# Per-engine step lists for the first and last pairs, and a first gather that does not wait for the constants

**Profiler page.** The page is one execution under the profiler, slowest core; times in us unless marked ns, Lnnn a source line. Parts: engine busy times, 40 slices in busy tenths (PEclk is TensorE's granted clock), DMA queues, the critical chain, the costliest instruction groups (busy, mean ns, idle before and its releaser), DMA issues.

```text
span 1498.0 us, 25657 instructions
## 1 busy us (share of the span) xinstructions
PE 1324.9 (88%) x8082; PEld 597.3 (40%) x8144; DVE 1101.6 (74%) x2348; ACT 762.4 (51%) x1191; POOL 653.0 (44%) x1245
## 2 busy tenths in 40 slices
PE   0355777999999999999999999999999999999988
PEld 0233343444444444435344444444443534333322
DVE  2426667887888888787888888888878887848444
ACT  0333445556464737465655646483746564453532
POOL 4457374636445463536363644536353433321000
PEclk9855788999999999999999999999999999999989
DMA  4012030302011020302030201102020202020000
GB/s 125 7 8 51 6 55 2 56 2 59 6 39 23 19 44 8 54 8 54 7 55 1 57 6 32 29 19 44 8 54 8 49 3 55 3 55 4 6 8 7
DMA packets 39908, 42.58 MB, mean 28 GB/s; under 512 B 23040, under 2 KB 33664, under 8 KB 38272
## 3 DMA queue, kind: packets, MB, share of 16 engines
q1 hardware_dynamic: 35760, 37.71, 10.8%
q0 software_dynamic: 4096, 4.20, 3.6%
HBM read 27.87 MB, written 14.02 MB: 28 GB/s over the span
## 4 chain that ended last, share of the span: by engine, by line
PE 61%; DVE 20%; issue 8%; ACT 5%; POOL 3%; DMA 1%; SPq 1%; DVEq 1%; ACTq 0%; POOLq 0%
PE psum L429 57%; DVE hh L1172 4%; DVE nm L1047 3%; PE psum L435 3%; ACT pr L796 2%; DVE xg L1165 1%; PE psum L523 1%; DVE mt L988 1%; DVE st L887 1%; DVE uT L940 1%; DVE st L889 1%; SPq L382 1%; DVE mt L1003 1%; DVE mt L1012 1%; ACT sl L832 1%
## 5 line engine op out<-in xcount | busy, mean ns | idle before, releaser
L1172 DVE TENSOR_TENSOR hh<-psum,sl 128x1024 f32<-128x1024 f32 x192 | 234.4, 1221 | 118.3 <-ACT sl L832 57.5
L832 ACT ACTIVATE sl<-psum 128x1024 f32<-128x1024 f32 x192 | 196.2, 1022 | 210.6 <-PE psum L429 196.7
L1047 DVE TENSOR_REDUCE nm<-psum 128x1 f32<-128x384 f32 (+3 forms) x352 | 210.6, 636 | 41.8 <-PE psum L429 41.5
L429 PE MATMUL psum<-xh,w 64*128 64x512 f32 x768 | 218.4, 642 | 7.5 <-DVE x L1073 4.8
L429 PE MATMUL psum<-xg,w 64*64 64x512 f32 (+1 forms) x1024 | 207.5, 618 | 4.9 <-DVE hh L1172 3.3
L796 ACT ACTIVATE pr<-psum 128x512 f32<-128x512 f32 (+1 forms) x352 | 172.4, 565 | 52.4 <-PE psum L429 51.2
L429 PE MATMUL psum<-hh,w 128*64 128x512 f32 x768 | 189.8, 601 | 0.0
L429 PE MATMUL psum<-maskb,identb 128*128 128x128 bf16 (+2 forms) x704 | 174.4, 248 | 8.8 <-issue 4.7
L1213 POOL DMA_INDIRECT x<-in_table,idxc x128 | 122.8, 959 | 41.7 <-issue 39.6
L429 PE MATMUL psum<-qs,ks 128*128 128x512 bf16 (+2 forms) x354 | 108.3, 356 | 19.0 <-DMA qs<-mscr 7.5
L429 PE MATMUL psum<-ks,qs 128*128 128x128 bf16 (+3 forms) x480 | 109.9, 302 | 11.6 <-DVE nm L1047 8.7
(11 more groups left out here) (224 smaller groups left out, 2286.1 us busy)
## 6 DMA issues: line engine op xcount, KB each, us to landing
qs<-qscr SPq DMA_DIRECT2D x32, 256.0 KB
qscr<-qp SPq DMA_DIRECT2D x16, 384.0 KB, 2.5
qs<-qscr SPq DMA_DIRECT2D x32, 128.0 KB
out<-ot SPq DMA_DIRECT2D x32, 128.0 KB, 2.0
kscr<-kp SPq DMA_DIRECT2D x16, 192.0 KB, 2.7
ks<-kscr SPq DMA_DIRECT2D x16, 192.0 KB
x<-in_table,idxc POOLq DMA_INDIRECT x128
ks<-kscr SPq DMA_DIRECT2D x16, 128.0 KB
```

The costliest lines, as they stand in the source:

```text
L429: return pe.matmul(out, lhsT, rhs, start=start, stop=stop, **k)
L832: act.activation(sl[:, u % 2, :, :], h1pair, ACT.Silu).then_inc(s["silu"], 1)
L1047: dve.tensor_reduce(out=nm[:, t, b * NH + h:b * NH + h + m], in_=sring[u % 2][:, 0:m * w].rearrange("p (h w) -> p h w", w=w), axis=AX, op= ...
L1172: tt(out=hh[:, k % 3, :, :], in0=h3pair, in1=sl[:, k % 2, :, :], op=ALU.mult).then_inc(s["hh"], 1)
```

**Timings so far.**

- time, median of 3 runs: 1499.84 us (1498.64 to 1500.05)
- profiled execution, its own time: 1499.77 us
- its span: 1498.0 us
- PE busy: 1324.9 us (88%)
- DVE busy: 1101.6 us (74%)
- ACT busy: 762.4 us (51%)
- POOL busy: 653.0 us (44%)
- mean granted clock of PE: 0.955

**Task.**

```python
h = tok(x, table)                              # gather of 64 columns
h = h + attn(layernorm(h), ...)                # mLSTM: scan over 512 steps, gates i, f, o, then an RMS norm
h = h + ffn(layernorm(h), ...)
# ffn: x += softmax(causal(q k / sqrt(16))) v @ wo     (4 heads, 2 kv heads, rope)
#      probs = softmax(rms(x) @ router); the 2 best of 8 experts, weights renormalised
#      x += sum_e weight_e * (silu(f @ w1_e) * (f @ w3_e)) @ w2_e      (all 8 experts computed)
```

**Modification.** Iterations 0 to 5 and 16 to 20 are no longer built from the fixed order: each engine has a list of (step, pair) for the part before the loop, `FILL`, and one for the part behind it, `TAIL`. Banks are taken there from strings of digits, one per step, and the waits for a bank follow from the order of TensorE's list. Where a bank's last reader at the end of the list differs from what the loop expects, TensorE waits for that reader before the loop. The loop keeps its orders and banks. The lists of `TAIL` have the steps in the order of before. GpSimd's wait for the loaded constants moves from before its first step to step m14 of pair 0; the small multiplication ahead of the gather reads `half3`, which GpSimd itself sets, and no longer `nscale`, which is loaded.

```diff
+        FILL = dict(
+            PE=("g4.0 g7.0 g8.0 g9.0 g5.0 g6.0 g15.0 m0.0 m1.0 m2.0 m4.0 m7.0 m8.0 m11.0 m9.0 m10.0 g4.1 g7.1 g8.1 "
+                "g9.1 g5.1 g6.1 g15.1 q0.0 m0.1 q1.0 q2.0 q3.0 b5.0 m1.1 m2.1 m4.1 m7.1 m8.1 m11.1 m9.1 b6.0 b8.0 "
...
+            DVE=("g1.0 g2.0 g6.0 g11.0 g13.0 g15.0 m2.0 m3.0 m4.0 m5.0 m6.0 m18.0 m19.0 g16.0 g1.1 g2.1 m9.0 m12.0 "
+                "m13.0 m14.0 g6.1 m15.0 m16.0 g11.1 g13.1 g15.1 m17.0 g16.1 q1.0 q2.0 q3.0 g1.2 m2.1 m3.1 g2.2 m4.1 "
...
+            POOL=("f0.0 g2.0 g3.0 f0.1 g15.0 m5.0 g16.0 g2.1 g3.1 m13.0 m14.0 f0.2 m16.0 g15.1 q2.0 q4.0 b38.0 b39.0 "
...
+        TAIL = dict(
+            PE=("x0.11 x1.11 a32.12 m0.14 a33.12 m1.14 b5.13 c0.11 m2.14 c1.11 m4.14 c2.11 x2.11 x3.11 d1.11 d2.11 "
...
+        FILL_BANKS = ("063420625062176412715763754765204247601523474406234633157105326060172435660424322663423047354016"
+            "0610610666666610610612234626")
...
+        CHANGED = [waits for waits, usual in zip(settle(FILL["PE"], FILL_BANKS, [[] for _ in range(8)]), at_end(FIRST - 1))
+                   if waits != usual]
...
-        def run(program, engine):
-
-            for it in range(FIRST):
-                program(it, active(it))
+        def run(body, engine, lists, steps):
+
+            for step, n in FILL[lists]:
+                body(step, n)
+            if lists == "PE":
+                for waits in CHANGED:
+                    for name, value in waits:
+                        pe.wait_ge(s[name], value)
             with engine.Fori(FIRST, NP) as it:
-                program(it, list(SKEW))
-            for it in range(NP, NP + SKEW["c"]):
-                program(it, active(it))
+                for step in steps:
+                    body(step, it - SKEW[step[0]])
+            for step, n in TAIL[lists]:
+                body(step, n)
...
-            pool.wait_ge(loaded, 16 * LOADS)
...
-                        tt(out=pad[:, 0:1], in0=nscale[:, 0:1], in1=nscale[:, 0:1], op=ALU.mult)
+                    tt(out=pad[:, 0:1], in0=half3[:, 0:1], in1=half3[:, 0:1], op=ALU.mult)
...
+                if step == "m14":
+                    if not later(n):
+                        pool.wait_ge(loaded, 16 * LOADS)
```

More of the change, by code:

```diff
@@ L226, in tower @@
             used[BANK[step]] = 100 + at
+        HOLD = dict(h0=[(2, "silu", NCH), (3, "silu", NCH)], c0=[(4, "hh", NCH), (5, "hh", NCH), (7, "moT", 1)],
+                    b6=[(0, "smax", len(MAXIMA)), (1, "smax", len(MAXIMA))],
+                    b23=[(0, "pexp", len(EXPS)), (1, "pexp", len(EXPS)), (5, "pexp", len(EXPS))], b24=[(7, "yT", 2)])
         USERS = [[] for _ in range(8)]
@@ L233, in tower @@
                     USERS[BANK[x]].append((x, READ[x]))
[L234 to L242, removed]
@@ L243, in tower @@
-            if step == "b24":
-                USERS[7].append((step, [("yT", 2)]))
+            for bank, name, k in HOLD.get(step, ()):
+                USERS[bank].append((step, [(name, k)]))
+        FILL = dict(
+            PE=("g4.0 g7.0 g8.0 g9.0 g5.0 g6.0 g15.0 m0.0 m1.0 m2.0 m4.0 m7.0 m8.0 m11.0 m9.0 m10.0 g4.1 g7.1 g8.1 "
[11 rows of a table added]
+            ACT=("g1.0 g4.0 g7.0 g8.0 g9.0 g5.0 g18.0 g17.0 g10.0 g19.0 g12.0 g14.0 m0.0 m1.0 m7.0 m8.0 g1.1 m11.0 "
[9 rows of a table added]
+            DVE=("g1.0 g2.0 g6.0 g11.0 g13.0 g15.0 m2.0 m3.0 m4.0 m5.0 m6.0 m18.0 m19.0 g16.0 g1.1 g2.1 m9.0 m12.0 "
[10 rows of a table added]
+            POOL=("f0.0 g2.0 g3.0 f0.1 g15.0 m5.0 g16.0 g2.1 g3.1 m13.0 m14.0 f0.2 m16.0 g15.1 q2.0 q4.0 b38.0 b39.0 "
[4 rows of a table added]
+            SP=("b41.0 b22.0 b41.1 b22.1 b41.2 b22.2 c23.0"),
+        )
@@ new lines, in tower @@
+        TAIL = dict(
+            PE=("x0.11 x1.11 a32.12 m0.14 a33.12 m1.14 b5.13 c0.11 m2.14 c1.11 m4.14 c2.11 x2.11 x3.11 d1.11 d2.11 "
[19 rows of a table added]
+            ACT=("b38.13 m0.14 m1.14 b39.13 b5.13 b40.13 c0.11 g1.15 c1.11 b41.13 c2.11 c3.11 g4.15 a34.12 c4.11 g7.15 "
[10 rows of a table added]
+            DVE=("g1.15 x0.11 x1.11 a32.12 a33.12 c0.11 m2.14 g2.15 c1.11 m3.14 m4.14 m5.14 x2.11 c2.11 x3.11 x4.11 "
[14 rows of a table added]
+            POOL=("b38.13 b39.13 b40.13 b41.13 g2.15 g3.15 m5.14 b42.13 a37.12 a38.12 m13.14 m14.14 m16.14 g15.15 "
+                "g16.15 q2.14 m17.14 q4.14 b38.14 b39.14 b40.14 b41.14 m5.15 b42.14 a37.13 a38.13 m13.15 m14.15 "
+                "m16.15 q2.15 m17.15 q4.15 b38.15 b39.15 b40.15 b41.15 b42.15 a37.14 a38.14 a37.15 a38.15"),
+            SP=("b41.13 b22.13 c23.11 b41.14 b22.14 c23.12 b41.15 b22.15 c23.13 c23.14 c23.15"),
+        )
@@ new lines, in tower @@
+        FILL_BANKS = ("063420625062176412715763754765204247601523474406234633157105326060172435660424322663423047354016"
+            "0610610666666610610612234626")
+        TAIL_BANKS = ("014567016016016016016666666660162346234601456701601601616166666606234234601460601616660623601466"
+            "01616660236016016663")
+        FILL, TAIL = [{engine: [(x.split(".")[0], int(x.split(".")[1])) for x in text.split()]
+                       for engine, text in lists.items()} for lists in (FILL, TAIL)]
@@ L288, in tower @@
         FIRST = SKEW["c"] + 1
[L290 to L305, removed]
+        PLACE, PRIOR = {}, {}
@@ new lines, in settle @@
+        def settle(seq, digits, last):
+            at = {x: i for i, x in enumerate(seq)}
+            held = [(bank, at.get((a, n), 0), at.get((b, n), len(seq))) for bank, runs in BUSY.items()
+                    for a, b in runs for n in range(NP) if (a, n) in at or (b, n) in at]
+            left = iter(digits)
+            for i, (step, n) in enumerate(seq):
+                for x in (step, TWIN.get(step)):
+                    if x in READ:
+                        bank = PLACE[x, n] = int(next(left))
+                        assert not any(bank == h and lo <= i <= hi for h, lo, hi in held), (x, n, bank)
+                        PRIOR[x, bank, n] = last[bank]
+                        last[bank] = [(name, upto(name, n, k)) for name, k in READ[x]]
+                for bank, name, k in HOLD.get(step, ()):
+                    PRIOR[step, bank, n] = last[bank]
+                    last[bank] = [(name, upto(name, n, k))]
+            return last
@@ new lines, in at_end, with home @@
+        def at_end(it):
+            return [[(name, upto(name, it - SKEW[step[0]], k)) for name, k in reads]
+                    for step, reads in [users[-1] for users in USERS]]
+        CHANGED = [waits for waits, usual in zip(settle(FILL["PE"], FILL_BANKS, [[] for _ in range(8)]), at_end(FIRST - 1))
+                   if waits != usual]
+        settle(TAIL["PE"], TAIL_BANKS, at_end(NP - 1))
+        def home(step, n):
+            return PLACE[step, n] if type(n) is int else BANK[step]
@@ L306, in before, with behind @@
+        def before(step, bank, n):
+            if type(n) is int:
+                return PRIOR[step, bank, n]
+            at = [u[0] for u in USERS[bank]].index(step)
+            prev, reads = USERS[bank][at - 1]
+            it = n + SKEW[step[0]] - (at == 0)
             return [(name, upto(name, it - SKEW[prev[0]], k)) for name, k in reads]
-        def behind(step, several, it, stages):
+        def behind(step, several, n):
             last = {}
             for bank in several:
[L312 to L323, removed]
-            return [(name, value) for name, (_, value) in last.items()]
@@ L326, in run @@
-        def run(program, engine):
-            for it in range(FIRST):
-                program(it, active(it))
+                if type(n) is int:
+                    for name, value in PRIOR[step, bank, n]:
+                        last[name] = max(last.get(name, (0, 0)), (value, value))
+                    continue
+                at = [u[0] for u in USERS[bank]].index(step)
+                prev, reads = USERS[bank][at - 1]
+                it = n + SKEW[step[0]] - (at == 0)
+                for name, k in reads:
+                    key = (-(at == 0), k)
+                    if name not in last or last[name][0] < key:
+                        last[name] = key, upto(name, it - SKEW[prev[0]], k)
@@ L384, in _ @@
             sp.dma_start(self32, a["sele"]).then_inc(loaded, 16)
[L386 to L420, removed]
@@ L422, in _, with body @@
-            run(program, sp)
+            def body(step, n):
+                misc = banks[home(step, n)] if step in BANK else None
+                if step == "b41":
+                    sp.wait_ge(s["p3"], upto("p3", n, 1))
+                    sp.dma_start(qscr.rearrange("(p d) g t -> (d g) p t", p=PIECES),
+                                 qp[:, :, :]).then_inc(s["qk_out"], 16)
+                    sp.wait_ge(s["p3"], upto("p3", n, 2))
+                    sp.dma_start(kscr.rearrange("(p d) g t -> (d g) p t", p=PIECES),
+                                 kp[:, :, :]).then_inc(s["qk_out"], 16)
+                    sp.wait_ge(s["qk_out"], full("qk_out", n))
```

(225 more changed lines are left out.)

1225 lines of the change are left out of this document (509 added, 716 removed), and 75 rows, old and new, of tables (ACT, DVE, PE, POOL).

**Effect.** Change in run time: -1.2%.

The changed kernel takes 1479.65 us, median of 4 runs (1478.98 to 1480.13), beside 1499.24 us for the kernel before in the same comparison: a ratio of 0.9882, 95% interval 0.9863 to 0.99. That is 19.6 us or 1.2% faster, less than half of the 42 us that were forecast, and at the very top of the range of 1434 to 1480. Where the text gives a time for one event, it is read from one profiled execution of each kernel.

A forecast was written before the change was run, and what follows sets the result against it. Before the hardware loop, TensorE was taken to be starved by one pair's chain rather than bound by its own work. Earlier gather 8, order 25 and denser work 9 sum to 42 us: 1458 us predicted, range 1434 to 1480.

The forecast's parts named there:

- the first removal: Before the loop: GpSimd's first gather, no longer waiting for the constants, starts about 10 us earlier; counted as 8 us.
- the second one: Before the loop: lists put the older pair first and fill holes with the next; 25 of 41 + 15 us of TensorE waits.
- The third term: Before the loop: denser TensorE work gives back a quarter of the clock loss, 9 us.
- the waits for the banks before the loop drain TensorE: Slower case, at the loop's entry: would cost the 42 us and 10 more, 1510 us; slower given 0.03.
- work planned too early: Slower case, in the lists: an engine waits for such work; with the bank waits, 1510 us; slower given 0.03.

**Why the prediction was wrong: the waits that it named were the first pair's own, or came back under another name.**

The direction was right, and so was the first removal. The prediction gave 8 us to the gather that no longer waits for the constants. VectorE takes up the first rows 7.1 us earlier, and with that part alone the span of the trace fell from 1498.0 to 1491.7 us. The reasoning held as well: in this stretch a shift at the start arrives nearly whole at the end, 6.6 us as 6.3.

The step that failed is the second one. The prediction read five of TensorE's waits before the loop, 56 us in all: for the normalised input (which enters the projections), for uT (made from them by the gates), for hn (what enters the attention behind the memory), for the mask rows and for va. It held that they arise where one pair's step stands behind another pair's, and took 25 us of them as gain from a better order.

The main cause of the measured outcome is that most of this time wasn't made by the order of the pairs. The waits for uT and hn, 24.3 of the 56 us, belong nearly whole to the first pair's own chain (10.6 and 11.5 us): with that pair run alone, TensorE waits 10.5 us for uT and 18.7 us for hn. In the changed kernel the two take 26.8 us. The wait for the normalised input, 17.0 us, went, but its place was taken by dlt, the chunk states of the memory. In the kernel before TensorE stood still for 4.8, 6.3 and 5.9 us, waiting for the next pair's input, just ahead of the steps that read dlt of the first three pairs; now it stands still for 5.5, 7.0 and 5.3 us at those steps themselves, and for 18.2 us in all. Between the steps from which dlt is made and those that read it lie a GpSimd multiplication and a chain of VectorE steps, and in the changed lists TensorE has little or nothing else to do there. Of the five, only the waits for the mask rows and va fell and left nothing in their place that the trace shows, from 14.7 to 4.1 us.

So the five waits by name fell by 25.1 us, from 56.0 to 30.9, which is the 25 that had been forecast, but that is luck: from the first matmul to the first result TensorE's idle time fell from 81.2 to 71.9 us, by 9.2 only.

By stretches: up to the first transpose of hn TensorE was idle for 36.7 us and is idle for 36.0 us, half of all that is left. Run with nothing else at all, the first pair takes 61.4 us from its first matmul to that event, 37.6 of them idle; in the changed kernel it takes 68.6, in the kernel before 71.4. At most some 7 us more were to be had there by giving the first pair the right of way. Some 9 us of the second pair's work on TensorE lie in that stretch now (32.6 us busy, 23.8 alone). Whether more could be put into the idle time without holding up the first pair, no run shows. The whole gain in idle time lies in the next stretch, from hn to about 90 us ahead of the first result: 42.9 us of idle time fell to 32.5.

In that stretch the first pair's own chain isn't the limit (from hn to the result it needs 139 us alone, 211.7 in the changed kernel), and what could still be had there stays open. The trials show that one wait can't be priced by itself; their ends are read from one trace each, since the intervals of the timed runs overlap with the changed kernel's. With GpSimd's lookups for the third pair placed behind a step of the first pair, hn came 3 us earlier and the end of the trace 7.0 us later. With the first two score steps of the first pair ahead of the second pair's state steps, these scores came 5.1 us earlier and the end 6.9 us later, since a wait of 10.2 us for loads replaced one of 6.96. With seven of those eight lookups left out, 8.75 us of work, the end came 2.6 us earlier. None shows that the 32.5 us are a floor: TensorE is busy 91.9 + 83.8 = 175.7 of the 211.7 us from hn to the first result.

The third term was sized too high as well. Denser work was to give back 9 us of the slow clock; TensorE's busy time up to the first result fell from 213.4 to 208.4 us, by 5.0, with nearly as many matmuls recorded (1174 and 1168). No run separates the clock's part in it. The granted clock, as a share of the higher of its two levels (2.4 GHz; the lower is 1.2), rose from 0.75 to 0.80 between hn and the last 87 us, and stayed at 0.64 to 0.65 ahead of hn, where TensorE went on idling for half of the time. The measured sum is 7.1 + 9.2 + 5.0 = 21.3 us at the first result, where 8 + 25 + 9 = 42 had been set.

The prediction feared that the waits for the banks before the loop drain TensorE. They cost little: the loop is left as it was, TensorE busy 842.75 of 862.70 us from the first result to 1180 us, and the 21.3 us are 19.9 one pair later and 20.1 at the last result, so its entry costs 1.4 us at most. It also feared work planned too early, and a small piece of that is there: GpSimd's lookups for the third pair hold up a step of the first pair by 5 us.

**What to carry to other kernels.**

Price a reordering by the idle time of a stretch between two events, not by the sum of the waits named in it: here the named waits fell by 25 us and the idle time by 9. Before a wait in a pipeline's start is counted as gain, run the first item alone: a wait that it has then is its own, and letting it go first does not take the wait away. Other items' work can fill it, which is another gain and has to be priced by what it holds up. And an item that reaches one event earlier need not be done earlier: look at what the in-order queue of the other engines has to do next.

**What the runs showed of the hardware.**

In the changed kernel the third pair's eight lookups occupied GpSimd for 9.8 us: each took 0.94 to 1.02 us, mostly 1.25 us from one to the next, and nothing else ran on GpSimd meanwhile.

VectorE and GpSimd slow each other. With GpSimd busy on 128x512 multiplications, VectorE's multiplication that makes hn of the first pair took 1.73 us in the changed kernel instead of the usual 0.69:

```profile
L1145 DVE TENSOR_TENSOR hn<-hc,mt x16: 691/693/1733, 103.7 to 1286.9; 128x512 f32<-128x512 f32 x16
```

The columns are minimum, median and maximum in ns. In the kernel before all 16 took 0.69 us, and so did the first pair's when it ran alone; in the trial that moved the third pair's lookups, GpSimd was issuing them at that time, and it took 0.70. In the trial with one lookup instead of eight the same multiplication took 0.68 us, and it was GpSimd's 128x512 multiplication beside it that took 1.79 us instead of 1.27. In that trial a 128x16 multiplication of GpSimd also took 1.10 us, beside a scan on VectorE, instead of the 0.22 that it took with the first pair alone. The Trainium skill says in "SBUF — State Buffer", section "Who interferes with whom", that a VectorE instruction with two inputs in SBUF contends with a GpSimd instruction that reads SBUF. VectorE's hn multiplication and GpSimd's 128x512 multiplications are of that kind, and the 1.73 against 0.69 us agree with it; that this is the cause, no run here shows.
